# A graph network kernel: order of SyncE's stores, buffers and small steps in the first and the norm block

## The chip, the cores and the metric

The kernel runs on one core of one Trainium2 chip. The metric is the device time of one execution in microseconds. Beside the timed executions there is one profiled execution, from which every row below comes; TensorE is PE, VectorE is DVE, ScalarE is ACT, GpSimd is POOL and SyncE is SP in the rows.

## The reference

x is 6250 nodes by 128 numbers. 106,250 edges (src, dst, type 0 to 7) are sorted by dst.

```python
# part 0: an edge network with a maximum per node, then batch norm
feat = concat([x[dst], x[src] - x[dst]])
m = mish(feat @ W1 + b1) @ W2 + b2
agg = segment_max(m, dst);  y = batchnorm(agg) * gamma + beta
x = layernorm(x + y)
# part 1: three relational convolutions, each a mean per relation and node
res = x @ res_w + res_b
h = x
for W, root, b in three layers:
    h = res + relu(segment_sum((h @ W[type])[src] / count[type, dst], dst) + h @ root + b)
out = layernorm(x + h)
```

`feat @ W1 + b1` splits by node: P = x(W1a - W1b) + b1 is read at dst, and Q = x W1b at src.

## The kernel before

The kernel is a row of blocks; at the end of each, all engines meet at a barrier.

The **first block** (0 to about 89 us, lines 317 to 644) makes the tables. SyncE and ScalarE's queue load dst, src, type and x (pieces 0 to 3 of chunks 0, 1-3, 4-7, 8-11, and a tail). The nodes are cut into 13 chunks of 512, the last of 128. For each chunk TensorE turns x (L603, "x turn") and multiplies it by both halves of W1 (L616, "products"); ScalarE copies the turned x (L557), then copies Q out of PSUM (L564); VectorE adds the bias to P (L434, "first part"); P is split in three bfloat16 parts, by ScalarE (L569, L574), VectorE (L441, "second part") and GpSimd (L398, "third part"). Each engine's order is written out by hand. ScalarE's step s does the copy of x of chunk s, Q and the first cast of chunk s-1, and the second cast of chunk s-2. SyncE stores Q (L347) and P (L355) in DRAM; there are two Q buffers and four P buffers, and a copy into a buffer waits until the store of what it held before has landed. Between the chunks TensorE turns four index tables (L592: src, lasts, type, rel), each only when the one before it has been copied out: the first three by ScalarE at the end of steps 2, 3 and 4 (L549). After its fifth third part GpSimd works out whether windows overflow (L408 to L418, some twenty small instructions, from lo_next and lo_pair that SyncE loads at L336 and L337); TensorE waits for that ahead of chunk 8's products (L633, L637), and VectorE for TensorE (L493), ahead of all it has left to do. GpSimd also fills a chunk of `acc` and of `cnt` behind each third part (L400, L401).

SyncE's order in this block: edge indices, W1, b1, x piece 1, types, the span table (L330), x pieces 2 and 3 (L315), the tail of x (L334), lo_next and lo_pair (L336, L337), lo_row (L339), rel_tab and reset_tab (L341, L343), and only then, chunk by chunk, Q and P, each behind a wait for it; behind Q of chunk 1 stand W2 and seven vectors (L350, L353).

The **edge block** (about 89 to 1160 us) gathers Q rows by indirect DMAs that GpSimd issues (L757), adds P, applies mish and W2, and keeps the maximum in `acc` and counts in `cnt`. The **norm block** (about 1160 to 1225 us, lines 1014 to 1143): TensorE turns `cnt` (L1034), ScalarE scales it (L1116), GpSimd clamps it (L1052), VectorE takes its reciprocal (L1079), GpSimd splits it in three bfloat16 parts (L1055 to L1058): the factor table, of rows of 48 bytes. Meanwhile VectorE takes the batch norm's statistics in five parts (L1072, L1075); then chunk by chunk the nodes are normalised (L1064, L1126), turned and added (L1043, L1045), layer-normalised (L1103 to L1108; ScalarE L1140), and stored by SyncE from three buffers (L1020). SyncE stores the factor table (L1025) behind the seventh chunk. The three **convolutions** (about 1225 to 4412 us) gather rows of the node table (L757) in the same way.

## Time and profile before

| | us |
|---|---|
| median of 3 timed runs (4423.05 to 4427.75) | 4426.51 |
| the profiled execution | 4413.52 |
| its span, first to last instruction | 4411.9 |
| GpSimd busy | 3213.3 (73%) |
| TensorE busy | 3246.3 (74%) |
| VectorE busy | 2693.7 (61%) |
| first block, until the edge block's first DMA is issued | 89.5 |

Busy shares are averages over very different stages. The gathers fill the edge block and the convolutions; in the first block and the norm block no engine is busy throughout, and what counts is which wait ends last.

### The profile page before, as it was taken

To read this page: it belongs to the slowest core of one execution; us is meant where nothing else is said; L and a number is where in the kernel's file an instruction comes from. 1 tells how busy PE (TensorE), PEld (TensorE's weight loads), DVE (VectorE), ACT (ScalarE), POOL (GpSimd) and SP (SyncE) were. 2 spreads that over 40 slices of the span, in tenths; PEclk is the share of its full clock that TensorE was granted. 3 is DMA by queue.
4 is the path that set the end of the run, shared out by engine and by line. 5 is a ranking of instruction groups with operands and counts; after the bars stand their busy time and mean duration, and the time that the engine had idled before them with its cause. 6 is when DMAs were issued, how large, how long until landed. Compare 5 with 4: busy or idle time off the path is not lost. (4 is left out here: it accounts for less than half of the span.)

```text
span 4411.9 us, 94959 instructions
## 1 busy us (share of the span) xinstructions
PE 3246.3 (74%) x18290; PEld 2675.6 (61%) x18290; DVE 2693.7 (61%) x10870; ACT 1487.8 (34%) x4297; POOL 3213.3 (73%) x3411
## 2 busy tenths in 40 slices
PE   4888888888657777777767767777776777677676
PEld 3566656565456666666656656666665666566665
DVE  4788888888756666666644444444444555555555
ACT  3667666667522222222221111111111222222221
POOL 5777777777367777777767777777776777777775
PEclk7877888888778778878877787777777777877777
DMA  5433333333232222222222222222222222222222
GB/s 143 110 97 98 95 98 98 98 97 98 52 72 70 69 70 69 70 69 69 70 57 65 65 65 65 65 65 66 65 65 58 72 72 72 72 72 72 72 72 59
DMA packets 367433, 336.61 MB, mean 76 GB/s; under 512 B 165833, under 2 KB 299925, under 8 KB 367382
## 3 DMA queue, kind: packets, MB, share of 16 engines
q0 software_dynamic: 106368, 217.81, 19.2%
q1 hardware_dynamic: 259636, 117.56, 10.3%
q10 hardware_dynamic: 1378, 0.69, 0.1%
q8 instruction: 16, 0.26, 0.0%
q14 instruction: 35, 0.29, 0.0%
HBM read 303.21 MB, written 32.45 MB: 76 GB/s over the span
## 5 line engine op out<-in xcount | busy, mean ns | idle before, releaser
L757 POOL DMA_INDIRECT rows<-h_tab,idx_stage x2493 | 2364.1, 948 | 818.2 <-issue 670.9
L1256 PE MATMUL bank<-arena,rows 128*128 128x128 f32 x4992 | 1105.4, 335 | 864.4 <-DMA rows<-h_tab,idx_stage 821.7
L1256 PEld LDWEIGHTS bank<-arena,rows 128*128 128x128 f32 x4992 | 797.0, 217 | 1127.3 <-DMA rows<-h_tab,idx_stage 1005.4
L1278 PE MATMUL bank<-arena,w_all 128*128 128x128 f32 x4992 | 1015.1, 388 | 2.5 <-ACT arena L1318 2.5
L757 POOL DMA_INDIRECT rows<-q_tab,idx_stage x831 | 796.6, 959 | 258.3 <-issue 232.3
L1278 PEld LDWEIGHTS bank<-arena,w_all 128*128 128x128 f32 x4992 | 972.8, 299 | 6.1 <-ACT arena L1318 3.1
L776 ACT CAST idx_stage<-src_c 128x4 int32 (+1 forms) x832 | 159.0, 191 | 2375.5 <-PE bank L1256 2305.5
L1423 DVE TENSOR_TENSOR acc<-acc,bank 128x16 f32 x2496 | 429.7, 172 | 655.7 <-PE bank L1278 382.7
L1404 DVE TENSOR_SCALAR arena<-iota_row,arena 128x128 f32<-128x128 f32 x1664 | 483.3, 369 | 15.2
L1318 ACT COPY arena<-bank 128x512 f32<-128x512 f32 x624 | 360.8, 578 | 0.1
L876 PE MATMUL bank<-ident,rows 128*128 128x128 f32 x832 | 207.9, 325 | 148.3 <-DMA rows<-q_tab,idx_stage 126.4
L889 PE MATMUL bank<-arena,w2m 128*128 128x512 f32 x416 | 314.5, 848 | 2.7 <-DVE arena L960 2.7
L960 DVE TENSOR_TENSOR_SCAN arena<-arena,bank 128x512 f32<-128x512 bf16 x208 | 252.8, 1215 | 44.6 <-PE bank L889 43.8
L986 DVE SCALAR_TENSOR_TENSOR acc<-bank,cols,acc 128x16 f32 x832 | 191.6, 230 | 84.2 <-DVE acc L989 0.9
L842 PEld LDWEIGHTS bank<-ident,arena 128*128 128x128 f32 x832 | 139.7, 181 | 168.0 <-issue 168.0
L858 PE MATMUL bank<-arena 128*128 128x16 f32 x1664 | 240.8, 278 | 0.0
L1392 DVE TENSOR_SCALAR arena<-iota_row,arena 128x128 f32<-128x128 f32 x832 | 235.5, 358 | 7.6
L858 PEld LDWEIGHTS bank<-arena 128*128 128x128 f32 x1664 | 229.2, 213 | 4.8
L876 PEld LDWEIGHTS bank<-ident,rows 128*128 128x128 f32 x832 | 104.6, 150 | 208.0 <-DMA rows<-q_tab,idx_stage 186.5
L1400 DVE COPY arena<-edge_keys 128x8 f32 (+1 forms) x416 | 82.1, 197 | 209.9 <-PE bank L1256 193.2
L906 ACT COPY arena<-bank 128x512 f32<-128x512 f32 x208 | 121.2, 583 | 236.0 <-PE bank L842 228.6
L1431 DVE TENSOR_TENSOR arena<-acc,arena 128x128 f32<-128x128 f32 x312 | 93.6, 300 | 159.8 <-DVE acc L1423 158.8
(203 smaller groups left out, 3905.2 us busy)
## 6 DMA issues: line engine op xcount, KB each, us to landing
rows<-h_tab,idx_stage POOLq DMA_INDIRECT x2493
arena<-reset_tab SPq DMA_DIRECT2D x104, 256.0 KB
arena<-h_tab SPq DMA_DIRECT2D x416, 64.0 KB, 1.8
h_tab<-arena SPq DMA_DIRECT2D x209, 64.0 KB, 2.1
p_ring<-p_tab SPq DMA_DIRECT2D x832, 12.0 KB
arena<-fac_tab SPq DMA_DIRECT2D x832, 0.8 KB
rows<-q_tab,idx_stage POOLq DMA_INDIRECT x831
arena<-rel_tab SPq DMA_DIRECT2D x208, 48.0 KB
```

Of the source, the lines that this page charges most:

```text
L757: pool.indirect_dma_start(rows[0:n, t, :], None, table, bass.IndirectOffsetOnAxis(ap=idx_stage[0:n, t:t + 1], axis=0)).then_inc(row_landed ...
L858: nc.tensor.matmul(best[:, t * WINDOW:(t + 1) * WINDOW], scanned_t[:, b, t, :], select_f[:, b, t, :], start=False, stop=True, skip_group_c ...
L876: nc.tensor.matmul(banks[slot][:, t * P:(t + 1) * P], rows[:, slot * GROUP + t, :], ident[:, :], start=(t == 0), stop=False, is_transpose= ...
L889: nc.tensor.matmul(banks[4][:, :], w2m[:, :], g_t[:, c, :], start=True, stop=True).then_inc(m_done, 1)
L960: nc.vector.tensor_tensor_scan(scanned[:, b, :], reset_ring[:, k, :], banks[4][:, :], 0.0, ALU.add, ALU.max).then_inc(scan_done, 1)
L986: nc.vector.scalar_tensor_tensor(out=acc[:, bass.ds(w, WINDOW)], in0=banks[6 + c][:, t * WINDOW:(t + 1) * WINDOW], scalar=cols[:, 0:1], in ...
L1256: last = nc.tensor.matmul(banks[c][:, t * P:(t + 1) * P], rows[:, slot * GROUP + t, :], onehot[:, c, t, :], start=(t == 0), stop=True, ski ...
L1278: last = nc.tensor.matmul(banks[4 + q][:, 0:2 * GROUP * WINDOW].rearrange("p (t n) -> p t n", n=WINDOW), w_here[:, r * P:(r + 1) * P], z_s ...
L1318: nc.scalar.copy(z_sb[:, q, half * GROUP:(half + 1) * GROUP, :, :], banks[half][:, :].rearrange("p (t r n) -> p t r n", r=R, n=WINDOW)).th ...
L1392: last = nc.vector.tensor_scalar(onehot[:, b, t, :], iota_row[:, :], key_now[:, b, t:t + 1], edge_fac[:, b, t:t + 1], ALU.is_equal, ALU.mult)
L1404: last = nc.vector.tensor_scalar(onehot[:, b, t, :], iota_row[:, :], keys_now[:, b, t, 0:1], keys_now[:, b, t, 1:2], ALU.is_equal, ALU.mult)
L1423: nc.vector.tensor_tensor(sums[:, bass.ds(w, WINDOW)], sums[:, bass.ds(w, WINDOW)], banks[4 + q][:, col:col + WINDOW], ALU.add).then_inc(m ...
```

## The change

SyncE issues x piece 2, then goes chunk by chunk at once: Q, P. The other loads and stores are spread behind them: x piece 3 and the tail behind Q of chunk 0; lo_next and lo_pair behind P of chunk 0; lo_row behind P of chunk 1; rel_tab behind P of chunk 2; reset_tab behind P of chunk 3; W2 and the vectors behind Q of chunk 4. Q gets four buffers; two of the P work buffers move to the memory of `edge_keys`. ScalarE copies an index table right behind its copy of x, ahead of Q. ScalarE clears all of `cnt` in step 0, reset_bf goes to step 1. GpSimd fills `acc` ahead of its wait, and clears `edge_keys` at the end of the norm block instead of the first block's start. TensorE makes chunk 0's products ahead of chunk 1's turn of x. In the norm block SyncE stores the factor table first, and VectorE takes the reciprocal behind the second part of the statistics instead of the fourth.

```diff
@@ -281,8 +281,8 @@
         xt = take([2, CHUNK])
         left = take([2, GROUP, P])
         p_parts = w_all[:, 0:2 * SPLIT * CHUNK].bitcast(BF16).rearrange("p (k t c d) -> p k t c d", k=4, t=GROUP, c=SPLIT)
-        q_rows = rows[:, 0:2 * GROUP, :].rearrange("p (k t) d -> p k t d", k=2)
-        left_more = rows[:, 2 * GROUP:4 * GROUP, :].rearrange("p (k t) d -> p k t d", k=2)
+        q_rows = rows[:, :, :].rearrange("p (k t) d -> p k t d", k=4)
+        left_more = edge_keys[:, 0:CHUNK, :].rearrange("p a b -> p (a b)").rearrange("p (k t d) -> p k t d", k=2, t=GROUP)
...
@@ -328,25 +328,17 @@
                 sp.wait_ge(span_ready, 1)
                 with nc.allow_non_contiguous_dma("one value per tile, rows of 256 bytes"):
                     sp.dma_start(span_tab[0:COLS].rearrange("(a q) -> q a", q=P), lo_c).then_inc(span_stored, 16)
-                    load_x(sp, 2)
-                    load_x(sp, 3)
-                    sp.wait_ge(tail_ready, 1)
-                    sp.dma_start(x_all[0:N - TILES_X * P, TILES_X, :], x[TILES_X * P:N, :]).then_inc(x_landed[len(PIECES)], 16)
-                    sp.wait_ge(span_stored, 32)
-                    sp.dma_start(lo_next, span_tab[1:COLS + 1].rearrange("(a q) -> q a", q=P)).then_inc(span_landed, 16)
-                    sp.dma_start(lo_pair, span_tab[2 * GROUP:COLS + 2 * GROUP].rearrange("(a q) -> q a", q=P)).then_inc(span_landed, 16)
-                    sp.wait_ge(table_turned, 1)
-                    sp.dma_start(lo_row, span_tab[0:COLS].rearrange("(a n) -> a n", a=1)).then_inc(lo_row_landed, 16)
-                    sp.wait_ge(rel_bf_ready, 1)
-                    sp.dma_start(rel_tab.rearrange("(a q) e -> q a e", q=P), rel_bf).then_inc(stored[0], 16)
-                    sp.wait_ge(reset_ready, 1)
-                    sp.dma_start(reset_tab.rearrange("(a q) e -> q a e", q=P), reset_bf).then_inc(stored[0], 16)
+                load_x(sp, 2)
                 for c in range(CHUNKS):
-                    k, n = c % 2, width(c) // P
+                    n = width(c) // P
                     sp.wait_ge(q_taken, c + 1)
                     sp.dma_start(q_tab[c * CHUNK:c * CHUNK + n * P, :].rearrange("(t p) d -> p t d", p=P),
-                                 q_rows[:, k, 0:n, :]).then_inc(q_stored[k], 16)
-                    if c == 1:
+                                 q_rows[:, c % 4, 0:n, :]).then_inc(q_stored[c % 4], 16)
+                    if c == 0:
+                        load_x(sp, 3)
+                        sp.wait_ge(tail_ready, 1)
+                        sp.dma_start(x_all[0:N - TILES_X * P, TILES_X, :], x[TILES_X * P:N, :]).then_inc(x_landed[len(PIECES)], 16)
+                    if c == 4:
                         sp.dma_start(w2m[:, :], w2).then_inc(landed, 16)
                         with nc.allow_non_contiguous_dma("one value per partition"):
                             for v, vec in enumerate([b2, gamma, beta, res_b] + list(conv_b)):
@@ -354,11 +346,27 @@
                     sp.wait_ge(p2_made, c + 1)
                     sp.dma_start(p_tab[c * CHUNK * SPLIT:(c * CHUNK + n * P) * SPLIT, :].rearrange("(t p c) d -> p t c d", p=P, c=SPLIT),
                                  p_parts[:, c % 4, 0:n, :, :]).then_inc(p_stored[c % 4], 16)
+                    if c == 0:
+                        with nc.allow_non_contiguous_dma("one value per tile"):
+                            sp.wait_ge(span_stored, 32)
+                            sp.dma_start(lo_next, span_tab[1:COLS + 1].rearrange("(a q) -> q a", q=P)).then_inc(span_landed, 16)
+                            sp.dma_start(lo_pair, span_tab[2 * GROUP:COLS + 2 * GROUP].rearrange("(a q) -> q a", q=P)
+                                         ).then_inc(span_landed, 16)
+                    if c == 1:
+                        sp.wait_ge(table_turned, 1)
+                        sp.dma_start(lo_row, span_tab[0:COLS].rearrange("(a n) -> a n", a=1)).then_inc(lo_row_landed, 16)
+                    if c == 2:
+                        with nc.allow_non_contiguous_dma("rows of 256 bytes"):
+                            sp.wait_ge(rel_bf_ready, 1)
+                            sp.dma_start(rel_tab.rearrange("(a q) e -> q a e", q=P), rel_bf).then_inc(stored[0], 16)
+                    if c == 3:
+                        with nc.allow_non_contiguous_dma("rows of 256 bytes"):
+                            sp.wait_ge(reset_ready, 1)
+                            sp.dma_start(reset_tab.rearrange("(a q) e -> q a e", q=P), reset_bf).then_inc(stored[0], 16)
                 sp.wait_ge(stored[0], 32)
                 sp.wait_ge(landed, 16 * (5 + LAYERS))
-                for k in range(2):
-                    sp.wait_ge(q_stored[k], 16 * ((CHUNKS + 1 - k) // 2))
                 for k in range(4):
+                    sp.wait_ge(q_stored[k], 16 * ((CHUNKS + 3 - k) // 4))
                     sp.wait_ge(p_stored[k], 16 * ((CHUNKS + 3 - k) // 4))
...
                 def third_part(c):
 
                     n = width(c) // P
+                    pool.memset(acc[:, c * CHUNK:c * CHUNK + n * P], -BIG)
                     pool.wait_ge(p1_made, c + 1)
                     pool.tensor_tensor(p_parts[:, c % 4, 0:n, 2, :], left_of(c), p_parts[:, c % 4, 0:n, 1, :],
                                        ALU.subtract).then_inc(p2_made, 1)
-                    pool.memset(acc[:, c * CHUNK:c * CHUNK + n * P], -BIG)
-                    pool.memset(cnt[:, c * CHUNK:c * CHUNK + n * P], 0.0)
...
@@ -555,13 +561,15 @@
                         if s >= 2:
                             act.wait_ge(pq_done, s - 1)
                         nc.scalar.copy(xt[:, s % 2, 0:w], banks[s % 2][:, 0:w]).then_inc(xt_copied, 1)
+                    if 2 <= s <= 4:
+                        table_copy((src_c, last_c, type_c)[s - 2], s - 1)
                     if 0 <= s - 1 < CHUNKS:
                         c = s - 1
                         k, n = c % 2, width(c) // P
                         act.wait_ge(pq_done, c + 1)
-                        if c >= 2:
-                            act.wait_ge(q_stored[k], 16 * (c // 2))
-                        nc.scalar.copy(q_rows[:, k, 0:n, :], banks[2 + k][:, 0:n * P].rearrange("p (t d) -> p t d", d=P)
+                        if c >= 4:
+                            act.wait_ge(q_stored[c % 4], 16 * (c // 4))
+                        nc.scalar.copy(q_rows[:, c % 4, 0:n, :], banks[2 + k][:, 0:n * P].rearrange("p (t d) -> p t d", d=P)
                                        ).then_inc(q_taken, 1)
...
                     if s == 0:
+                        nc.scalar.activation(cnt, ident[0:R, None, :].to_broadcast([R, NP // P, P]), ACT.Copy, scale=0.0)
+                    if s == 1:
                         act.wait_ge(runs_ready, 1)
                         nc.scalar.activation(reset_bf, starts, ACT.Copy, scale=-BIG).then_inc(reset_ready, 1)
-                    if s == 2:
-                        table_copy(src_c, 1)
-                    if s == 3:
-                        table_copy(last_c, 2)
-                    if s == 4:
-                        table_copy(type_c, 3)
...
                 for s in range(CHUNKS + 1):
+                    if s == 1:
+                        products(0)
                     if s < CHUNKS:
-                        n = width(s) // P
-                        pe.wait_ge(x_landed[piece_of(s)], 16)
-                        if s >= 2:
-                            pe.wait_ge(xt_copied, s - 1)
-                        for t in range(n):
-                            last = nc.tensor.transpose(banks[s % 2][:, t * P:(t + 1) * P], x_all[:, s * GROUP + t, :], ident[:, :])
...
-                        last.then_inc(pq_done, 1)
+                        turn_x(s)
+                    if s >= 2:
+                        products(s - 1)
...
@@ -1014,16 +1025,15 @@
         with nc.Block() as block:
             @block.sync
             def _(sp):
+                sp.wait_ge(spread_ready, 1)
+                with nc.allow_non_contiguous_dma("rows of 48 bytes"):
+                    sp.dma_start(fac_tab.rearrange("(t p) m -> p t m", p=P),
+                                 factor_parts.rearrange("p t c r -> p t (c r)")).then_inc(stored2[0], 16)
                 for c in range(CHUNKS):
                     n = width(c) // P
                     sp.wait_ge(scaled, c + 1)
                     sp.dma_start(x1_tab[c * CHUNK:c * CHUNK + n * P, :].rearrange("(t p) d -> p t d", p=P),
                                  x1_rows[:, c % 3, 0:n, :]).then_inc(chunk_stored[c % 3], 16)
-                    if c == CHUNKS // 2:
-                        sp.wait_ge(spread_ready, 1)
-                        with nc.allow_non_contiguous_dma("rows of 48 bytes"):
-                            sp.dma_start(fac_tab.rearrange("(t p) m -> p t m", p=P),
-                                         factor_parts.rearrange("p t c r -> p t (c r)")).then_inc(stored2[0], 16)
...
+                pool.memset(edge_keys[:, :, 1], 0.0)
...
-                    if s == PARTS - 2:
+                    if s == 1:
                         dve.wait_ge(select_ready, 1)
                         nc.vector.reciprocal(factor, factor).then_inc(recip_ready, 1)
```

## Rows read from the trace of the kernel before

**Rows 1.** The page, part 5: the larger gather group; busy us, mean ns | idle before
```profile
L757 POOL DMA_INDIRECT rows<-h_tab,idx_stage x2493 | 2364.1, 948 | 818.2 <-issue 670.9
```
**Rows 2.** Timeline of SyncE's queue, first block: start us, us, what
```profile
12.12 11.39 SPq L315 DMA_DIRECT2D res_buf<-in_x_dram  x2
23.56 3.17 SPq L334 DMA_DIRECT2D res_buf<-in_x_dram  x1
...
28.22 1.50 SPq L337 DMA_DIRECT2D arena<-span_tab  x1
...
32.44 0.87 SPq L355 DMA_DIRECT2D p_tab<-w_all  x1
...
89.50 0.33 SPq L805 DMA_DIRECT2D arena<-rel_tab  x1
```
**Rows 3.** Issue to landing: L315 issued at 12.12, L337 issued at 28.22
```profile
DMA to landing us min/median/max: 16.2/16.2/16.2
...
DMA to landing us min/median/max: 3.9/3.9/3.9
```
**Rows 4.** Lines of ScalarE, first block: busy us, mean ns | idle before, releasers
```profile
L564 ACT COPY rows<-bank 128x512 f32<-128x512 f32 (+1 forms) x13 | 7.3, 562 | 22.5 <-DMA q_tab<-rows 18.3 <-PE bank L616 4.1
```
**Rows 5.** Timeline of TensorE, first block
```profile
37.94 1.73 PE L592 MATMUL bank<-ident,arena 128*128 128x128 f32 x7 [8.81 <-ACT last_c L549]
39.46 1.06 PE L603 MATMUL bank<-ident,res_buf 128*128 128x128 f32 x4
40.31 2.34 PE L616 MATMUL bank<-w_pq,arena 128*128 128x128 f32 x16
...
46.74 0.60 PE L603 MATMUL bank<-ident,res_buf 128*128 128x128 f32 x4
47.17 1.95 PE L616 MATMUL bank<-w_pq,arena 128*128 128x128 f32 x16
```
**Rows 6.** Timeline of GpSimd, first block
```profile
53.43 1.08 POOL L398 TENSOR_TENSOR w_all<-arena,w_all 128x512 bf16<-128x512 f32 x1
...
55.41 0.20 POOL L408 TENSOR_TENSOR arena<-arena 128x7 f32<-128x7 f32 x1
...
60.86 0.22 POOL L418 TENSOR_SCALAR arena<-arena 128x1 f32<-128x1 f32 x1
```
**Rows 7.** Timeline of VectorE, first block
```profile
62.04 0.55 DVE L494 TENSOR_REDUCE arena<-bank 1x3 f32<-1x384 f32 x1 [1.86 <-PE bank L637]
...
79.00 0.69 DVE L441 TENSOR_TENSOR rows<-rows,w_all 128x512 f32<-128x512 f32 x1 [0.58 <-ACT w_all L569]
```
**Rows 8.** Stretches: length, PE, PEld, DVE, ACT, POOL busy, PEclk, DMA share, GB/s
```profile
54.00:56.00 2.00, 1.88 (x17) 1.69 (x16) 0.35 (x1) 0.00 (x0) 1.88 (x5) 1.00 0.96 304
```
**Rows 9.** Timeline of ScalarE: first block, then norm block
```profile
14.58 0.95 ACT L577 ACTIVATE arena<-arena 128x896 bf16<-128x896 f32 x1 [7.06 <-DVE arena L465]
...
1169.93 5.42 ACT L1118 ACTIVATE acc<-ident 128x6272 f32<-128x6272 f32 x1
...
1217.96 1.50 ACT L1140 ACTIVATE arena<-bank,arena 128x128 f32<-128x128 f32 x4 [8.04 <-DMA h_tab<-arena]
```
**Rows 10.** Timeline of SyncE's queue, norm block: the first seven node stores
```profile
1193.00 11.40 SPq L1020 DMA_DIRECT2D h_tab<-arena  x7
```
**Rows 11.** L1025, the factor table's store: from issue to landing
```profile
DMA to landing us min/median/max: 13.1/13.1/13.1
```
**Rows 12.** Timeline of GpSimd, norm block
```profile
1170.12 2.52 POOL L1052 TENSOR_SCALAR arena<-arena 128x392 f32<-128x392 f32 x1 [29.69 <-ACT arena L1116]
...
1182.23 0.90 POOL L1058 TENSOR_TENSOR arena<-arena 128x392 bf16<-128x392 f32 x1
1184.14 0.77 POOL L1064 TENSOR_SCALAR arena<-acc,norm 128x512 f32<-128x512 f32 x1 [1.01 <-DVE norm L1088]
```
**Rows 13.** Timeline of VectorE, norm block
```profile
1170.13 1.45 DVE L1072 SCALAR_TENSOR_TENSOR acc<-acc 128x1250 f32<-128x1250 f32 x1
...
1176.32 2.59 DVE L1079 RECIPROCAL arena<-arena 128x392 f32<-128x392 f32 x1
```

More of the change, by code:

```diff
@@ L225, in build_gnn @@
         x_landed = [sem(f"x_landed{k}") for k in range(5)]
-        q_stored = [sem(f"q_stored{k}") for k in range(2)]
+        q_stored = [sem(f"q_stored{k}") for k in range(4)]
         p_stored = [sem(f"p_stored{k}") for k in range(4)]
@@ L384, in _ @@
                 pool.memset(miss_bias[:, :], -1.0 / P)
-                pool.memset(edge_keys[:, :, 1], 0.0)
                 pool.drain().then_inc(consts_ready, 1)
@@ L595, in _, with turn_x, products @@
                 pe.wait_ge(consts_ready, 1)
+                def turn_x(s):
+                    n = width(s) // P
+                    pe.wait_ge(x_landed[piece_of(s)], 16)
+                    if s >= 2:
+                        pe.wait_ge(xt_copied, s - 1)
+                    for t in range(n):
+                        last = nc.tensor.transpose(banks[s % 2][:, t * P:(t + 1) * P], x_all[:, s * GROUP + t, :], ident[:, :])
+                    last.then_inc(x_turned, 1)
+                def products(c):
+                    k, n = c % 2, width(c) // P
+                    pe.wait_ge(xt_copied, c + 1)
+                    if c == 0:
+                        pe.wait_ge(w1_ready, 1)
+                    if c >= 2:
+                        pe.wait_ge(left_ready, c - 1)
+                        pe.wait_ge(q_taken, c - 1)
+                    for t in range(n):
+                        for half in range(2):
+                            last = nc.tensor.matmul(banks[4 - 2 * half + k][:, t * P:(t + 1) * P], xt[:, k, t * P:(t + 1) * P],
+                                                    w_pq[:, half * P:(half + 1) * P], start=(t == 0), stop=True,
+                                                    skip_group_check=True)
+                    last.then_inc(pq_done, 1)
```

16 lines of the change are left out of this document (1 added, 15 removed).

## The prediction

> **What bounds the kernel now.** The page's part 5 comes first: a gather takes 0.95 us and another 0.33 passes before the next one [rows 1]; the edge block and the convolutions have 3324 of them, which is some 4.2 ms of the 4.41. The change touches none of them, so only the first block (89.5 us [rows 2]) and the norm block (65 us) can move, and each microsecond by which one of them ends earlier is one off the total. A view of the whole kernel says nothing about 1% of the span; I read each engine's timeline in those two blocks, and asked at every stall what released it.
>
> First block. SyncE is held 11.39 us by the last two pieces of x, then by the tail and the two span loads (I read it as a full queue), and the first store of P comes at 32.44 [rows 2]. ScalarE's Q copies wait 18.3 us for stores, the third one first [rows 4]. Behind the Q copy on ScalarE stands the copy of an index table, and TensorE turns the next one only after it (37.94, with 8.81 us of idle time before), ahead of chunk 4: that is why x of chunk 4 is turned at 39.46 [rows 5], though its piece landed at 12.12 + 16.2 = 28.3 [rows 2, 3]. From there a chain runs on: products, Q, both casts, GpSimd's fifth third part at 53.43, its two fills, its small steps from 55.41 to 61.08 [rows 6], TensorE's small turn, VectorE at 62.04 [rows 7]. After that VectorE is busy all but some 2 us until 84.4, then the last store of P lands, and the next block's first DMA is issued at 89.50 [rows 2].
>
> Norm block. The factor table's 6272 rows of 48 bytes are stored in the middle and take 13.1 us to land [rows 11]; the node stores behind them are late and ScalarE waits 8.04 us for a buffer [rows 9]. After that wait only two chunks are left.
>
> **Part by part, first block.** The new limit is piece 2 of x, at 28.3 as before, since as now only the span table's store is ahead of it. Before that come products of chunk 0 first, table copies ahead of Q, and no wait for a Q buffer until chunk 4. TensorE then has done src, lasts and type by about 25: type waits for the copy of lasts, which no longer waits for a store but only for ScalarE's step 2 to end, at about 22. So TensorE waits for x. ScalarE's clearing of `cnt` has 6272 elements per partition, as its clearing in the norm block, which took 5.42 us [rows 9]; it fills 7.5 to 12.9, where ScalarE now idles (7.06 us ahead of 14.58 [rows 9]). Without that cover it would cost 5.4. The reset cast (0.95) in step 1 costs nothing for the same reason as all that ends before 28.3. GpSimd's clearing of `edge_keys` stands now ahead of a wait for src, and then behind its last piece of the norm block: nothing both ways.
>
> The chain from 28.3, with the durations of before. Turn of chunk 4 and products of chunk 3, as from 39.46 to 42.65, 3.2 (TensorE has idled, so at the slower pace) [rows 5]: 31.5. Meanwhile ScalarE copies x and the type table. Turn of rel, 1.7 as lasts' [rows 5]: 33.2. Chunk 5's turn and chunk 4's products, 46.74 to 49.12, 2.4 [rows 5]: 35.6. The next pair the same, less what overlaps: 37.9. ScalarE then copies Q of 5 (0.56 [rows 4]), and casts P of 5 and of 4 (as long; VectorE's 0.69 [rows 7] is partly beside the first): 39.8. GpSimd's fifth third part 1.08: 40.9; the fills behind it, until 55.41 now, no longer stand there. Small steps 5.67 [rows 6]: 46.5; TensorE 0.96, from 61.08 to 62.04 [rows 6, 7]: 47.5. VectorE is there **14.6 us earlier.**
>
> What could be late in its place is SyncE. Issue by issue: Q of 0 at about 17 (0.6), piece 3 until 12.12 + 11.39 + 0.6 = 24.1, the tail 3.2, P of 0 0.9: 28.2; the span loads 3.0 (two like the 1.50): 31.2, landed 3.9 later, 35.1 [rows 2, 3], five before GpSimd asks for them at 40.9. Q of 1 and P of 1 are issued by 33.2 and land by about 36.5; ScalarE asks for that Q buffer at 37.9. The eight small loads now stand ahead of P of 4, whose buffer is wanted for P of 8, after 47.5. Bandwidth: a chunk of P and Q is 655 KB, 2.2 us at the 304 GB/s of a full stretch [rows 8], against 2.4 us of TensorE: just enough, with a backlog of about 3 us at first, which four buffers bear. So the store order is costed at nothing in this chain, and its failure is a rival.
>
> After 47.5 VectorE's list is the same. Its short waits for ScalarE behind a late Q buffer (0.58 the longest [rows 7]) go in part: 0.7. The last third parts have two fills less each ahead of them (54.51 to 55.41 in [rows 6]): 1.0 off the last store. What follows it stays. First block: 14.6 + 0.7 + 1.0 = **16.3 us**. Bounds: 9 if the stores hold ScalarE (below); 22 if piece 2 lands 4 earlier, with piece 3 no longer beside it in the queue, and TensorE loses nothing by its slower pace (2).
>
> **Norm block.** The factor table is ready after VectorE's reciprocal (2.59) and GpSimd's steps from 1178.91 to 1183.13, 4.2 [rows 12, 13]. The reciprocal comes at 1170.2 and not at 1176.3, but there it must wait for GpSimd's clamp, which started at 1170.12 and took 2.52 [rows 12]. That is a new wait on the path: behind it on VectorE stand the statistics of three parts, and behind those all chunks. Its price is between 0.6 (a like step of 512 columns in 0.77, so 392 in 0.6 [rows 12]) and 2.5. I take 1.1: the clamp began beside a 1.45 us step of VectorE [rows 13], and 2.52 - 1.45 = 1.07 is left if it stood still meanwhile; with VectorE waiting there is no such step. In the Trainium skill, "SBUF — State Buffer", section "Who interferes with whom", says that only the port pair shared by VectorE and GpSimd causes contention, and that it is an exclusive lock. By that rule the new wait is the 1.1; by the row's duration alone it would be 2.5, and the forecast 1.4 higher.
>
> The factor table is then stored at 1171.3 + 2.6 + 4.2 = 1178.1 and landed at 1191.2; the first node store comes at 1193.0 + 1.1 [rows 10]. No node store meets it, and the 8.04 wait goes, since stores follow each other at 11.40 / 6 = 1.9 us and three buffers give each of them more than 3. **8.0 - 1.1 = 6.9 us**, bounds 5.5 and 7.4.
>
> **Sum.** 16.3 + 6.9 = 23.2. The profiled execution took 4413.5 (span 4411.9): 4413.5 - 23.2 = 4390.3. The timed runs of before have a median of 4426.5, 13 above it, and the changed kernel is timed as they were: 4426.5 - 23.2 = **4403.3 us**.
>
> **Rivals.**
> Stores hold ScalarE (smaller gain). SyncE is one queue, and Q of 1 stands behind piece 3, the tail, P of 0 and two loads. If issuing Q of 0 into the full queue costs a hold of its own like the 10 us of piece 3, Q of 1 lands at 46 instead of 36.5, and ScalarE's Q of 5 waits 7 us on the chain. Gain 9.3 + 6.9 = 16.2: 4410. For it: the 11.39 us [rows 2]. Against it: both holds wait for the same places to come free, so they should overlap.
>
> More comes free (larger gain): 22 + 6.9 = 28.9: 4397.6. For it: piece 2 took 16.2 us for 1 MB [rows 3] beside piece 3. Against it: it is ahead of piece 3 in the queue.
>
> The norm block gives nothing, because the table's store still meets the node stores: 4410. Its margin is 2.9 us; against it is that nothing else is stored then.
>
> No change to be measured: both small cases together, 9.3 + 0: 4417.
>
> Slower: the gathers. If the moved work shifts how they meet the other engines and their pitch of 1.28 us grows by 10 ns, that is +33, and 33 - 23 = +10: 4436. It decides from 23.2 / 3324 = 7 ns. For it: the timed runs lie 13 us above the profiled one, and only a long stretch can hold that. Against it: no line or buffer of those stages is changed.
>
> **Numbers.** Forecast 0.60 (own range 4397 to 4409), stores hold 0.15, more free 0.10, norm nothing 0.05, no change 0.06, slower 0.04. A measurement of this kernel tells about 0.2% (9 us) from no change. Faster 0.90, same 0.06, slower 0.04. Range 4394 to 4415.
>
> **What would show it.** Right: x of chunk 4 turned at 28 us; GpSimd's small steps from 41; VectorE's L494 near 47; the edge block's first DMA near 73; no wait of ScalarE for q_tab above 1 us; in the norm block the clamp at 1.1 us with VectorE waiting for it, no late wait for h_tab, and 7 us less. Wrong: TensorE waiting for piece 2 beyond 29; Q copies waiting for q_tab around 38; span loads landing after 41; the edge block or a convolution longer by more than 5 us.

## The result, and the profile after

The changed kernel took 4395.93 us (median of four, 4387.31 to 4399.48); before took 4424.78 (median of four, 4422.97 to 4427.75). The ratio is 0.9936 [0.9921, 0.9951]: faster by 28.9 us, where 23.2 was forecast. The time forecast, 4403.3, lies 7.4 us above the median. The median is inside the range, but 1.1 us below the own range of the forecast's case (4397 to 4409), on the side of the case in which more comes free. The profiled executions differ by 26.3 us of span (4411.9 and 4385.6); everything below is read from these two.

Where the time went, by stages cut at the same instructions in both traces (first DMA of the edge block, first step of the batch norm's statistics, first DMA of the convolutions):

| stage | before | after | difference | forecast |
|---|---|---|---|---|
| first block | 89.50 | 69.72 | -19.8 | -16.3 |
| edge block | 1074.42 | 1073.57 | -0.9 | 0 |
| norm block | 61.60 | 55.63 | -6.0 | -6.9 |
| convolutions | 3186.38 | 3186.68 | +0.3 | 0 |

The two long stages, whose code is unchanged, are also the measure of what one profile can tell: over the fourteen profiles of this study the edge block is between 1071.6 and 1082.9 us, the convolutions are between 3183.1 and 3192.3. So the blocks are compared by their own times and not by spans.

SyncE's queue in the first block of the changed kernel (start us, us, what it issues), against [rows 2]:

```profile
11.97 0.88 SPq L315 DMA_DIRECT2D res_buf<-in_x_dram  x1
15.90 6.58 SPq L335 DMA_DIRECT2D q_tab<-rows  x1
22.69 1.52 SPq L315 DMA_DIRECT2D res_buf<-in_x_dram  x1
24.26 2.57 SPq L340 DMA_DIRECT2D res_buf<-in_x_dram  x1
26.87 1.09 SPq L347 DMA_DIRECT2D p_tab<-w_all  x1
...
69.72 0.33 SPq L816 DMA_DIRECT2D arena<-rel_tab  x1
```

The queue is still held by x, but now under another name: the issue of the first Q chunk takes 6.58 us behind piece 2 (0.51 us late in the block), and piece 3 is out by 24.21, where the prediction had 24.1. So one hold took the other's place and did not come on top of it. The first store of P is issued at 26.87 instead of 32.44. The waits of ScalarE over the whole first block, after (us in total, times, longest), show what became of the 18.3 us of [rows 4]:

```profile
ACT arena L563 <- PE bank L606: 8.3, 4, 3.2
ACT w_all L577 <- DVE arena L440: 7.3, 5, 3.6
ACT rows L572 <- PE bank L620: 3.6, 3, 2.5
```

No line of that answer names q_tab or p_tab: ScalarE waits for TensorE and VectorE alone. TensorE, GpSimd and VectorE along the chain to the facts, after, against [rows 5 to 7] (start us, us, what, idle time before and its releaser):

```profile
25.35 1.72 PE L595 MATMUL bank<-ident,arena 128*128 128x128 f32 x7 [3.37 <-ACT last_c L555]
26.87 1.06 PE L606 MATMUL bank<-ident,res_buf 128*128 128x128 f32 x4
27.73 2.18 PE L620 MATMUL bank<-w_pq,arena 128*128 128x128 f32 x16
29.99 0.96 PE L595 MATMUL bank<-ident,arena 128*128 128x128 f32 x7
...
37.42 1.09 POOL L406 TENSOR_TENSOR w_all<-arena,w_all 128x512 bf16<-128x512 f32 x1 [0.36 <-ACT w_all L582]
38.47 0.21 POOL L414 TENSOR_TENSOR arena<-arena 128x7 f32<-128x7 f32 x1
...
43.78 0.22 POOL L424 TENSOR_SCALAR arena<-arena 128x1 f32<-128x1 f32 x1
...
44.64 0.55 DVE L500 TENSOR_REDUCE arena<-bank 1x3 f32<-1x384 f32 x1 [2.62 <-PE bank L648]
```

x of chunk 4 is turned at 26.87 instead of 39.46, and the facts (L500, the L494 of before) start at 44.64 instead of 62.04: 17.4 us earlier. From there to the next block's first DMA it is 25.1 us, before 27.5.

The norm block, after: GpSimd, VectorE and SyncE, against [rows 9 to 13].

```profile
1149.48 1.22 POOL L1062 TENSOR_SCALAR arena<-arena 128x392 f32<-128x392 f32 x1 [30.32 <-ACT arena L1127]
...
1150.79 2.60 DVE L1090 RECIPROCAL arena<-arena 128x392 f32<-128x392 f32 x1 [1.21 <-POOLq L1063]
...
1158.72 0.40 SPq L1030 DMA_DIRECT2D fac_tab<-arena  x1
1174.51 20.77 SPq L1035 DMA_DIRECT2D h_tab<-arena  x13
DMA to landing us min/median/max: 11.1/11.1/11.1
```

The clamp takes 1.22 us now that VectorE waits for it, the table leaves at 1158.72 and lands 11.1 later (last line, L1030), 4.7 us ahead of the first node store, and ScalarE has no wait for h_tab left.

### The profile page after: what moved, and what is told of

Same layout as the page of the kernel before. It is cut to its first block and busy times, and to the rows that moved or that the text cites. A ratio compares the mean times of both kernels' runs of the same rounds, so it can differ in the third digit from the quotient of the medians.

```text
span 4385.6 us, 94946 instructions
## 1 busy us (share of the span) xinstructions
PE 3233.6 (74%) x18290; PEld 2672.1 (61%) x18290; DVE 2701.8 (62%) x10870; ACT 1492.3 (34%) x4298; POOL 3205.3 (73%) x3398
## 5 line engine op out<-in xcount | busy, mean ns | idle before, releaser
L953 DVE TENSOR_SCALAR arena<-bank 128x512 f32<-128x512 f32 x208 | 143.3, 689 | 81.0 <-PE bank L890 61.9
```

## Experiments

Each was profiled once and timed beside the kernel before. The measured numbers, in us; the ratio is to before, and the last column is the ratio times 4424.8 less 4424.8:

| run | first block | norm block | ratio [95%] | timed difference |
|---|---|---|---|---|
| before | 89.50 | 61.60 | 1 | |
| the change | 69.72 | 55.63 | 0.9936 [0.9921, 0.9951] | -28 |
| first block alone | 69.78 | 61.72 | 0.9953 [0.9937, 0.9970] | -21 |
| norm block alone | 92.00 | 55.41 | 0.9986 [0.9976, 0.9995] | -6 |
| SyncE's old order | 75.09 | 56.20 | 0.9946 [0.9929, 0.9962] | -24 |
| two Q buffers | 78.18 | 55.48 | 0.9955 [0.9938, 0.9972] | -20 |
| late table copies | 84.43 | 56.07 | 0.9971 [0.9960, 0.9981] | -13 |
| reciprocal a part later | 70.64 | 55.22 | 0.9938 [0.9921, 0.9955] | -27 |
| factor table in the middle | 71.07 | 62.51 | 0.9958 [0.9942, 0.9974] | -19 |
| small steps early | 71.24 | 55.95 | 0.9946 [0.9929, 0.9962] | -24 |
| fills late | 71.86 | 55.68 | 0.9952 [0.9936, 0.9968] | -21 |
| table copies only | 84.21 | 60.13 | 0.9983 [0.9973, 0.9994] | -8 |
| four Q buffers only | 84.49 | 61.49 | 0.9985 [0.9974, 0.9995] | -7 |
| three edits on top | 72.29 | 53.64 | 0.9941 [0.9925, 0.9958] | -26 |

Where a run leaves the first block as it is in the change, it took 69.72, 69.78, 70.64 and 71.07; as before, 89.50 and 92.00. Differences under some 1.5 us in that column (2.5 in the old block) are therefore not read from the column, but only from rows of single operations. The norm block took 55.41 to 56.20 in the seven profiles that have its changed code, and 60.13 to 61.72 in the four that have the old: there 0.8 us (1.6 in the old code) are the least that the column can tell.

### The two halves alone

```diff
 # first block alone: the changed kernel with the norm block of before
-                    if s == 1:
+                    if s == PARTS - 2:
                         dve.wait_ge(select_ready, 1)
 # (and the factor table's store again at c == CHUNKS // 2)
 # norm block alone: the kernel before with these two edits the other way round
```

> The change's first block with the norm block of before (factor table stored behind the seventh chunk, reciprocal behind the fourth part). Theory: the two blocks add. First block ends at 69.7 us as with the whole change (89.5 before), norm block 61.6 us as before with its 8.0 us wait for h_tab; total 19.8 + 0.9 us below before in the profile, ratio about 0.9955. Rival, that the first block's gain is partly given back later (in the edge block's gathers): first block 69.7, but the edge block over 1076 us and the total less than 15 us below before.

> Only the norm block of the change (factor table stored first, reciprocal behind the second part), first block as before. Theory: first block 89.5, norm block 55.6 us instead of 61.6, total 6.0 us less, ratio 0.9986; VectorE waits about 1.2 us for the clamp, ScalarE never above 0.5 us for h_tab. Rival, that the 8 us wait comes from somewhere else than the table's store (the node stores' own rate): the wait stays within 3 us of 8, and the total is that of before.

The halves add up: 19.7 from the one (89.50 to 69.78) and 6.2 from the other (61.60 to 55.41), beside 19.8 and 6.0 together. In the first run ScalarE's wait for h_tab is back (7.2 us, once), and the clamp is as long as before, because it runs beside VectorE's statistics again:

```profile
1154.36 2.52 POOL L1063 TENSOR_SCALAR arena<-arena 128x392 f32<-128x392 f32 x1 [31.92 <-ACT arena L1128]
```

In the second it takes 1.23 again. Neither half changes the other's block by more than its profiles scatter. In the first run the edge block took 1078.4 us, over the 1076 that the rival named; but the total is 21 us lower, and seven of the fourteen profiles have an edge block over 1076, one of them with four Q buffers as the only change.

### What makes the first block shorter: order, buffers, copies

```diff
 # SyncE's old order: SyncE issues as in the kernel before, with four Q buffers
+                    load_x(sp, 2)
+                    load_x(sp, 3)
+                    sp.wait_ge(tail_ready, 1)
 ...
                 for c in range(CHUNKS):
 # two Q buffers, the rest as changed
-                        if c >= 4:
-                            act.wait_ge(q_stored[c % 4], 16 * (c // 4))
+                        if c >= 2:
+                            act.wait_ge(q_stored[c % 2], 16 * (c // 2))
 # late table copies: at the end of ScalarE's step, as before
-                    if 2 <= s <= 4:
-                        table_copy((src_c, last_c, type_c)[s - 2], s - 1)
                     if 0 <= s - 1 < CHUNKS:
 ...
+                    if 2 <= s <= 4:
+                        table_copy((src_c, last_c, type_c)[s - 2], s - 1)
```

> The change with SyncE's order in the first block as before (pieces 2 and 3 of x, tail, span loads, lo_row, rel and reset tables ahead of the first store; W2 and vectors behind Q of chunk 1), four Q buffers kept. Theory, that both the buffers and the order are needed: x of chunk 4 is turned at 27 to 28 us as with the change, but the first Q and P stores come at 32, P's buffer of chunk 1 is free only after the eight small loads at about 42, so ScalarE waits some 6 us for p_tab and 2 us for q_tab, GpSimd's small steps start at about 44 to 45 (38.5 with the change) and the first block ends at 75 to 76: 6 us above the change, ratio to before about 0.995. Rival, that four Q buffers and the earlier table copies do it all: the first block ends within 1.5 us of 69.7.

> The change with two Q buffers instead of four, all else kept. Theory, that SyncE's order alone is not enough, since Q of chunk 2 then waits for the store of chunk 0, which is issued at 16 but lands behind piece 2 of x at about 27, and Q of 3 for a store issued at 30.5 that lands at 33: ScalarE waits 2 us for the first, 3 for the second and about 2 for later ones, the small steps start at 43 and the first block ends 4 to 6 us later than with the change (74 to 76). Rival, that the buffers beyond two are not needed once SyncE stores at once: within 1 us of 69.7.

> The change with ScalarE's copies of the index tables at the end of steps 2 to 4, as before, all else kept. Theory, that in the change it is the copy of lasts, not piece 2 of x, that TensorE waits for last ahead of chunk 4 (type's turn at 25.35, piece 2 landed at 26.5): the copy moves behind two casts, type's turn to about 28.5, x of chunk 4 to 30 (26.87 with the change), and the first block ends 3 to 4 us later, at 73. Rival, that the place in the step costs nothing once no store is waited for: within 0.7 us of 69.7.

Old order: 75.09, as expected, but by smaller waits than expected: ScalarE waits 3.6 us for P buffers, in two waits, and never for Q. TensorE's wait for piece 2 and the longer of ScalarE's two:

```profile
27.33 1.12 PE L597 MATMUL bank<-ident,res_buf 128*128 128x128 f32 x4 [3.64 <-DMA res_buf<-in_x_dram]
...
41.19 0.62 ACT L568 CAST w_all<-arena 128x512 bf16<-128x512 f32 x1 [3.35 <-DMA p_tab<-w_all]
```

The first row is hardly a price of the order: x of chunk 4 is turned 0.5 us later than in the change. TensorE was early there because the edge types landed later in this execution (GpSimd's cast of them starts at 16.03, and at 13.64 in the change), which kept GpSimd's fills away from VectorE's copy; the run with fills late, below, shows what they do to it. What the order costs shows further on: GpSimd's small steps start at 43.45 instead of 38.47.

Two Q buffers: 78.18, some 2 to 4 more than expected. The waits of ScalarE:

```profile
ACT rows L573 <- DMA q_tab<-rows: 21.4, 9, 3.8
```

This is more waiting in total than before the change (18.3), and yet the block is 11.3 us shorter: they are many and short (3.8 at most, 7.6 before), only one of them, of 2.2 us at 27.5, stands ahead of a table copy, and TensorE didn't wait for that copy. A total of waits doesn't say what a block pays for them.

Late copies: 84.43, and 73 had been expected. Here the reading behind the prediction fell. There is not one wait for a store ahead of chunk 4, and still the copies cost 14.7 us. TensorE in that run:

```profile
25.01 1.73 PE L595 MATMUL bank<-ident,arena 128*128 128x128 f32 x7 [7.10 <-ACT src_c L555]
...
32.71 1.73 PE L595 MATMUL bank<-ident,arena 128*128 128x128 f32 x7 [2.91 <-ACT last_c L555]
34.23 1.06 PE L606 MATMUL bank<-ident,res_buf 128*128 128x128 f32 x4
...
42.00 1.71 PE L595 MATMUL bank<-ident,arena 128*128 128x128 f32 x7 [3.29 <-ACT keys L555]
```

Three table turns, 7.7 and 9.3 us apart, each waiting for the copy of the table before it. That is a ring through three engines: the turn of a table stands ahead of the next x chunk on TensorE; its products come next; VectorE adds the bias; ScalarE casts the sum; and only behind that cast stands the copy that the next table's turn waits for. With the copy ahead of Q it depends on no product of its own step, and the ring is open. The new theory was then that before the change two locks held the same door: the ring, and the late Q store.

### Each lock alone, from the kernel before

```diff
 # table copies only: the kernel before, with
+                    if 2 <= s <= 4:
+                        table_copy((src_c, last_c, type_c)[s - 2], s - 1)
                     if 0 <= s - 1 < CHUNKS:
 # four Q buffers only: the kernel before, with P work buffers and the clearing of edge_keys
 # moved as in the change, to make room, and with
-                        if c >= 2:
-                            act.wait_ge(q_stored[k], 16 * (c // 2))
+                        if c >= 4:
+                            act.wait_ge(q_stored[c % 4], 16 * (c // 4))
```

> The kernel before with one part of the change: ScalarE copies the index tables ahead of Q. Late copies took 14.7 us from the change. Theory, that there are two locks in a row, the ring of table turns and copies (one step of ScalarE for each) and the wait for Q's stores, each hiding the other: alone this part gives 5 to 8 us (first block 82 to 84.5), since Q of chunk 2 still waits until 35 for the store of chunk 0. Rival, that the table copies alone are most of the gain: first block at 75 or less.

> The kernel before with one part of the change: four Q buffers (with what makes room for them, the clearing of edge_keys in the norm block). Theory, as for the copies alone: the wait for q_tab goes, but the ring of table turns and copies, some 7.7 us a step, stays, so the first block ends at 84 to 86 us, as with late copies in the change (84.4). Rival, which is the working of the forecast: without the wait for the store x of chunk 4 is turned at 28 and the first block ends at 76 or less.

Both as expected: 84.21 and 84.49, 5.3 and 5.0 us less than before (7.8 and 7.5 less than the other profile of the old first block, 92.00; the timed differences are 8 and 7). TensorE with the copies alone:

```profile
27.13 1.12 PE L599 MATMUL bank<-ident,res_buf 128*128 128x128 f32 x4 [1.16 <-DMA res_buf<-in_x_dram]
...
39.19 1.72 PE L588 MATMUL bank<-ident,arena 128*128 128x128 f32 x7 [8.23 <-ACT keys L549]
```

and ScalarE, in the same run:

```profile
35.68 0.58 ACT L566 COPY rows<-bank 128x512 f32<-128x512 f32 x1 [10.81 <-DMA q_tab<-rows]
```

x of chunk 4 is turned at 27.13, almost as in the change, and then the turn of rel, one step on, stands at 39.19, since ScalarE waits 10.81 us for a store. TensorE with the four buffers alone:

```profile
24.50 1.72 PE L590 MATMUL bank<-ident,arena 128*128 128x128 f32 x7 [6.18 <-ACT src_c L547]
...
32.29 1.73 PE L590 MATMUL bank<-ident,arena 128*128 128x128 f32 x7 [2.91 <-ACT last_c L547]
...
41.58 1.64 PE L590 MATMUL bank<-ident,arena 128*128 128x128 f32 x7 [3.29 <-ACT keys L547]
```

No wait for a store is left, and the ring of the late-copies run stands there within half a microsecond. So each lock, opened alone, gives some 5 to 8 us, since the other one holds at nearly the same place. The run with SyncE's old order has both open: 14.4 us. It also has the moved clearings and TensorE's new order of the first chunks, whose share was not measured; no run has the two locks open and nothing else. By [rows 6] the two fills that stood behind GpSimd's fifth third part, from 54.51 to 55.41, were 0.9 us of the path. The order gives the last 5.4.

### The norm block: where the reciprocal and the store stand

```diff
 # reciprocal a part later, in the changed kernel
-                    if s == 1:
+                    if s == 2:
                         dve.wait_ge(select_ready, 1)
 # factor table in the middle, in the changed kernel
+                    if c == CHUNKS // 2:
+                        sp.wait_ge(spread_ready, 1)
+                        sp.dma_start(fac_tab..., factor_parts...)
```

> The change with VectorE's reciprocal behind the third part of the statistics instead of the second. Theory, that VectorE's wait for the clamp (1.21 us) is the price of the change there: the wait goes, the factor table is ready less than 1 us later and lands at about the first node store, norm block 54.2 to 54.6 us instead of 55.6. Rival, that the time to the first chunk is set by TensorE's lower clock, which takes up what VectorE saves: norm block within 0.4 of 55.6.

> The change with the factor table stored behind the seventh chunk as before, and the reciprocal still behind the second part. Theory, that the store's place alone makes the 8 us wait and the reciprocal's place alone the 1.2 to 2.1: norm block 55.6 + 8.1 = 63.7 us, 2.1 more than before the change. Rival, that the wait comes from the table being ready late: 55.6.

The store in the middle: 62.51 (63.7 expected), with the wait for h_tab back at 6.6 us, although the table is ready as early as in the change (15.4 us after the start of the block in both). So the late wait is made by the place of the store and not by when the table is ready; the early reciprocal only makes the early store possible.

The later reciprocal: VectorE's wait of 1.21 is gone, and the first scaled chunk comes 2.06 us earlier. But the block is 55.22 and not 54.2 to 54.6. The rest went to TensorE's clock (stretch: length, PE, PEld, DVE, ACT, POOL busy, PEclk, DMA share, GB/s; then TensorE's own rows):

```profile
1180.00:1182.00 2.00, 1.07 (x6) 0.69 (x6) 1.86 (x14) 2.00 (x7) 0.00 (x0) 1.00 0.42 123
1182.00:1184.00 2.00, 2.00 (x7) 1.28 (x6) 1.18 (x9) 2.00 (x8) 0.77 (x1) 0.50 0.35 107
...
1183.42 1.91 PE L1055 MATMUL bank<-res_buf,ident 128*128 128x512 f32 x2
```

In the middle of the chunks the granted clock falls from 1.00 (2.4 GHz) to 0.50 (1.2 GHz), after stretches in which TensorE was busy 1.02 and 1.07 of 2 us, and a pair of turns that takes 1.02 us at full level takes 1.91. That the clock is the rest is shown by the run with three edits together, below: its norm block has the same code as this one, and took 53.64. There TensorE was as little busy (0.93 and 1.17 us of 2), the clock stayed at 1.00, and the same pairs take 1.02:

```profile
1176.00:1178.00 2.00, 1.17 (x6) 0.69 (x6) 1.79 (x13) 2.00 (x7) 0.00 (x0) 1.00 0.44 131
1178.00:1180.00 2.00, 1.84 (x7) 0.69 (x6) 1.52 (x10) 2.00 (x7) 0.77 (x1) 1.00 0.39 113
```

So the later reciprocal gives some 2 us where the clock holds, and 0.4 where it falls; which of the two an execution gets, the code does not decide.

### Small steps early, fills late, and three edits together

```diff
 # small steps early: GpSimd's fact steps behind three third parts
-                for c in range(5):
+                for c in range(3):
                     third_part(c)
 # fills late
-                pool.memset(hot[:, :, :], 0.0)
-                pool.memset(p_ring[:, :, :], 0.0)
 ...
                 pool.tensor_scalar(pair[:, 2:3], breach, 0.0, None, ALU.is_gt).then_inc(order_known, 1)
+                pool.memset(hot[:, :, :], 0.0)
+                pool.memset(p_ring[:, :, :], 0.0)
 # three edits on top: range(4), fills late, reciprocal at s == 2
```

> The change with GpSimd's small steps (5.5 us, for which TensorE and VectorE wait) behind its third part of chunk 2 instead of chunk 4. Theory, that the end of the first block hangs on when these steps end: they start at 33.1 and end at 39, before TensorE is through with chunk 7's products at 39.9, so VectorE's list starts at 40.5 instead of 44.6 and the first block ends 3.5 to 4 us earlier, at 66, if the third parts of chunks 3 and 4, now 5 us later, hold no P buffer. Rival, that they do, or that the stores' bandwidth (300 GB/s in this stretch) sets the end: 69 to 70.

> The change with GpSimd's two fills of hot and p_ring (2.8 us) moved from 15 us to behind its small steps. In the change VectorE's copy into lasts (L473) took 3.71 us instead of 1.59 and ended with GpSimd's fills. Theory, that it stood still for them: it takes 1.1 to 1.6 us, the first part of chunk 1 comes at about 19.9 instead of 22.0, lasts is copied out 2 us earlier, and TensorE then waits for piece 2 of x at 26.5: the first block gains no more than 0.4 us (69.0 to 70.0). Rival, that the copy is slow by itself at that place: L473 still 3.7.

> The change with three further moves: GpSimd's small steps behind its third part of chunk 3 instead of 4, its two fills of hot and p_ring behind the small steps, and the reciprocal behind the third part of the statistics. Theory: steps from 36.5 to 42, VectorE's list at 42.8 instead of 44.6, no P buffer late as it was with the steps behind chunk 2; first block 67.7 to 68.5, norm block 54.2 to 55.2 where the clock does not fall, total 2 to 3 us below the change in the profile. Rival, that the third parts held back cost ScalarE a P buffer again: first block 69.5 or more.

Small steps early: 71.24, not 66; the rival's mechanism held, and cost more than its 69 to 70. GpSimd's late third parts delay P stores, and ScalarE waits for P buffers. VectorE works in order, and so the facts are behind an addition that waits for ScalarE. ScalarE's waits and VectorE's rows:

```profile
ACT w_all L577 <- DMA p_tab<-w_all: 7.6, 2, 4.0
...
45.29 0.69 DVE L447 TENSOR_TENSOR edge_keys<-edge_keys,w_all 128x512 f32<-128x512 f32 x1 [3.17 <-ACT w_all L577]
45.90 0.54 DVE L500 TENSOR_REDUCE arena<-bank 1x3 f32<-1x384 f32 x1
```

Fills late: 71.86, where 69.0 to 70.0 was expected. The premise held: in the change, VectorE's copy L473 takes 3.71 us beside GpSimd's two fills and the first fill of `acc` behind them, which run from 15.00 to 18.16,

```profile
14.99 3.71 DVE L473 COPY arena<-arena 128x889 f32<-128x889 f32 x1
...
15.00 0.95 POOL L398 MEMSET hot<- 128x1024 bf16 x1
15.89 1.81 POOL L399 MEMSET p_ring<- 128x2048 bf16 x1
17.63 0.53 POOL L404 MEMSET acc<- 128x512 f32 x1
```

and with the fills moved away, in the run with fills late:

```profile
14.31 0.68 DVE L473 COPY arena<-arena 128x889 f32<-128x889 f32 x1
...
26.56 1.11 PE L606 MATMUL bank<-ident,res_buf 128*128 128x128 f32 x4 [3.97 <-DMA res_buf<-in_x_dram]
...
30.88 1.68 PE L595 MATMUL bank<-ident,arena 128*128 128x128 f32 x7
```

This execution alone would not show it, since the edge types landed late in it (GpSimd's cast of them starts at 19.98), so that the fills would have come behind the copy in their old place too. The run with SyncE's old order shows it with the fills in their place, 2.2 us later than in the change:

```profile
14.80 0.68 DVE L464 COPY arena<-arena 128x889 f32<-128x889 f32 x1
...
17.22 0.95 POOL L389 MEMSET hot<- 128x1024 bf16 x1
```

And in the run with three edits together, where the types landed as early as in the change and the two fills are moved, the copy takes 1.08, beside one fill of `acc` of 0.53.

The 3 us that are saved end at piece 2: TensorE has its tables turned and waits 3.97 us for x, to within 0.3 of where it turned x in the change (26.87). After that wait its products and rel's turn are slower (3.62 and 1.68 us, 2.18 and 0.96 in the change), the granted clock is 0.50 from 26 to 32 us, and the facts come at 46.27, 1.6 later. So the lock was off the path by a hair (in the change piece 2 landed at 26.47, 0.4 before its turn), and taking it away exposed the landing of piece 2.

Three edits together: first block 72.29 (67.7 to 68.5 expected), norm block 53.64 (the best of all runs). The facts start at 44.58, as in the change; what is longer comes behind them. GpSimd and VectorE in that run:

```profile
50.13 1.14 POOL L404 TENSOR_TENSOR w_all<-edge_keys,w_all 128x512 bf16<-128x512 f32 x1
...
53.21 1.15 POOL L404 TENSOR_TENSOR w_all<-edge_keys,w_all 128x512 bf16<-128x512 f32 x1 [1.48 <-ACT w_all L582]
...
50.22 1.65 DVE L509 TENSOR_SCALAR even_base<-even_base,arena 1x224 f32<-1x224 f32 x1
...
53.26 1.12 DVE L515 TENSOR_TENSOR arena<-facts_row 1x1 f32<-1x1 f32 x1
```

The two VectorE steps take 0.32 and 0.14 us in the change. Here each begins just after a third part of GpSimd began, and ends with it or with the short fill behind it: GpSimd's third parts fall on VectorE's fact steps. These two steps are 2.3 us longer, and the stretch from the facts to the next block is 2.6 longer (27.7 for 25.1). It takes more than the late fills for that: in the run with fills late alone the same two steps take 0.32 and 0.14, and the stretch 25.6. Whether they meet hangs on a few tenths of a microsecond. In the total it is as fast as the change (0.9941 and 0.9936, intervals on top of each other). No run beats the change.

## Why the prediction was right, and where it was not

**Bound and sign.** Right. The gain is in the two short blocks, and the gathers did not shift (edge block -0.9, convolutions +0.3, far less than they vary). The slower rival decided from 7 ns a gather; none was seen.

**First block, chain to the facts: 14.6 forecast, 17.4 measured.** Right in kind. In the four profiles with this code of the first block the facts start at 44.18 to 45.18, so the 2.8 us between are more than their scatter; the old code has them at 62.04 and 64.52. Every marker of the list came, each a little early: x of chunk 4 at 26.87 (28), GpSimd's small steps from 38.47 (41), the facts at 44.64 (47), the next block's first DMA at 69.72 (73). The lead grew along the chain as follows. Chunk 4 turned 1.4 early: the landing of piece 2 was taken as that of before, 28.3, and in the run with fills late, where TensorE waits for it, it is there at 26.5. That looks like the "more free" rival in small, but most of it is the execution that was read: from issue to landing piece 2 took 16.2 us in the kernel before [rows 3], 14.7 to 15.5 in four other profiles with the old order, and 14.4 to 15.3 with the new. The order gives some 0.5 us there, not 4. The turn of rel was costed at the slower pace, 1.7, and took 0.96 after 4.6 us of busy TensorE, at a granted clock of 1.00: 0.7. The other 0.7 is in small pieces: the products of chunk 3 (2.18, not 2.34), GpSimd's small steps (5.5, not 5.67), and from their end to VectorE 0.6 and not 0.96. Together 2.8, the difference.

**Two steps of it were wrong, and the number does not show it.** "TensorE then has done src, lasts and type by about 25" and waits for x: it did not. The turn of type ran from 25.35 to 27.07 and had waited 3.37 us for the copy of lasts, which waited in turn for ScalarE's cast and that for VectorE, whose copy of 0.68 us took 3.71 beside GpSimd's fills. That x came at nearly the same moment is chance; the late-fills run shows the two limits one behind the other. The second is the weighty one: "that is why x of chunk 4 is turned at 39.46", because ScalarE's third Q copy waits for a store. By the runs this was half the cause. The store's lock alone open gives 5.0 us, the copies' alone 5.3, both, with the smaller moves, 14.4. The prediction had both parts in the change and so came out near; asked for one part alone it would have given that part most of the gain, as the expectation of the late-copies run did, which was 11 us off.

**SyncE.** Right: the two holds overlapped (24.1 forecast for piece 3, 24.21 measured), there is no wait for q_tab, and the rival of stores that hold ScalarE fell. What it took for that is shown by the runs: with two Q buffers 8.5 us are lost, with the old order 5.4.

**Behind the facts: 1.7 forecast, 2.4 measured.** Of the right size, not taken apart further.

**Norm block: 6.9 forecast, 6.0 measured.** The wait of 8.0 went, as said: from the first node store to the end the block is 8.1 us shorter. The new wait for the clamp was sized at 1.1, from the 2.52 less VectorE's 1.45 beside it, and measured 1.21, with the clamp at 1.22. The Trainium skill's page "SBUF — State Buffer", section "Who interferes with whom", says that the port pair of VectorE and GpSimd is an exclusive lock; the trace agrees: alone 1.22 and 1.23, beside a statistics step 2.52 and 2.52. From the start of the block to the norm it is 1.4 longer (20.1 before, 21.55 after), but to the first scaled chunk 2.1 (27.55, 29.69). The other 0.7, for which the forecast had no term, is TensorE's clock. Stretch and TensorE's rows, after:

```profile
1168.00:1170.00 2.00, 2.00 (x6) 1.19 (x5) 1.33 (x9) 0.00 (x0) 0.77 (x1) 0.50 0.03 8
1170.00:1172.00 2.00, 2.00 (x7) 1.23 (x6) 0.95 (x5) 0.21 (x1) 0.00 (x0) 0.58 0.00 0
...
1169.21 1.92 PE L1055 MATMUL bank<-res_buf,ident 128*128 128x512 f32 x2
```

TensorE begins its turns at 0.50 in both kernels; here the second chunk's pair of turns is still at that level and takes 1.92 us, where in the kernel before it took 1.02. The change did not bring that: with the old code of the norm block the same pair took 1.02, 1.02, 1.49 and, with the first block alone, 1.90; with the changed code between 1.02 and 1.92. In the profile with SyncE's old order, where it took 1.02, the first node store comes 1.55 us later than before (30.63 and 29.08 from the start of the block), which is the price of the wait alone. Between any profile with the old code and any with the changed code the block gained 3.9 to 6.3 us, so the forecast of 6.9 was somewhat high whatever the clock did.

**The sum against the median.** 16.3 + 6.9 = 23.2 became 19.8 + 6.0 = 25.8 in the blocks. The medians differ by 28.9, with an interval from 22 to 35; the 3 us between lie within what the profiles of unchanged stages scatter, and no cause was looked for. The forecast erred to the low side by 3.5 us in the first block and to the high side by 0.9 in the norm block.

## What to carry to other kernels

When a stall names one releaser, ask what would release the same instruction next if that one came at once. Here a store and a ring through three engines held the same table copy; each alone gave 5 us, both with the smaller moves around them 14, and only a run with one of them undone shows it. A step that depends on nothing of its own round, as the copy of a table here, goes ahead of the steps that do, on every in-order engine. And before work is moved to an idle stretch of GpSimd, look at what VectorE does in that stretch: the idle time may be its neighbour's.

## What the runs showed of the hardware

- VectorE and GpSimd hold each other up in both directions: GpSimd's 392-column clamp 1.22 us alone and 2.52 beside VectorE's 1.45; VectorE's 889-column copy 0.68 alone and 3.71 beside three fills of GpSimd that run for 3.16 us; a step on one single value 0.14 alone and 1.12 beside a third part. A fill, which reads nothing, held this copy up as a subtraction held up the step on one value.
- What is queued ahead holds SyncE, whatever it issues next: two pieces of x in a row held it for 11.39 us before [rows 2], 0.88 of them for the first, and now the Q store behind one piece, a quarter of its size, is the issue that takes 6.58, where a Q store late in the block takes 0.51. Piece 3 is out at about the same moment in both (23.51, 24.21).
- TensorE's clock has a price in short stages, and it scatters. With the changed norm block the second pair of turns took between 1.02 and 1.92 us; with the reciprocal a part later the same code took 55.22 us where the granted clock fell to 0.50 in its middle and 53.64 where it did not. In the first block the products of chunk 3 took 3.62, 3.62 and 3.40 us in the three profiles in which TensorE had just waited 3.6 to 4.0 us for piece 2, and 1.95 to 2.82 in the four with the change's own first block. That waiting is what made them slow is not shown, since the runs with two Q buffers and with small steps early had 3.62 and 3.44 without such a wait. A gain that only makes TensorE wait sooner may come to nothing.
- Two profiles of the same code differ by up to 11 us in a stage of 1075 us and by 9 us in one of 3190. A gain of 20 us is seen in the total, but a part of it only in its own block.
